# Graph convolution in one pass: chunked late columns, partial sums in SBUF, three early column blocks

## The chip, the cores and the metric

The kernel runs on the 8 cores of one Trainium2 chip. Every core runs the same program; the graph convolution (the stage that is changed) is computed in full by each core from its own copy of the inputs in device memory. The metric is the device time of the slowest core in microseconds (us). A core has TensorE (PE), whose weight loads are a row of their own (PEld), VectorE (DVE), ScalarE (ACT), GpSimd (POOL) and SyncE (SP), which here only starts DMAs. Each engine works through its own queue in order and waits at semaphores for the others.

## What is computed

A network of two layers over 3327 nodes with 256 features. Its first step is a graph convolution with a dense adjacency matrix:

```python
D = jnp.sum(adj, axis=1)
d_inv_sqrt = jnp.power(D + 1e-09, -0.5)
adj_norm = adj * d_inv_sqrt[:, None] * d_inv_sqrt[None, :]
h = adj_norm @ x            # x: the layer-normed input, 3327 x 256
out = jax.nn.relu(h @ W.T + b)
# x = x + out
```

A mixer of tokens, a graph attention that needs the largest value of each row of `adj`, and a second mixer follow. They are the same code before and after.

## The kernel before

All of it is in `stage_gcn` (L166 to L475), called from `two_layers`. Nodes are padded to 26 tiles of 128 (NT). `X` holds the input, `xs` the layer-normed tokens times the inverse root of their degree. The transposed product h.T (256 features, as 2 halves c, by 3328 nodes) is summed over 26 tiles of source nodes; its columns are 6 blocks of 512 and one of 256. PSUM has 8 banks of 512 fp32 values a partition, all in the tile `acc`, so 4 blocks with 2 halves fill it.

**Sweep, tiles t = 0 to 25.** SP loads a row tile `gc_rows` (for degree and maximum, a ring of 3) and a column tile `gc_cols` of 4 x 512 columns (a ring of 4). ScalarE sums the rows with a copy that accumulates (L296) and takes the root (L299). VectorE forms degree (L413) and variance times degree (L415), the layer norm's moments (L406, L407), the scale (L420), the scaled tokens `gc_xs` (L421) and the rows' maximum (L423). TensorE multiplies in plain fp32 (L353): 8 products of 512 columns a tile, two records each in the trace.

**Late columns.** The other three blocks (512, 512, 256 columns) are multiplied after the sweep in split form. ScalarE rounds an operand to fp32r (`r_hi` L321, `xs_hi` L313), another engine forms the remainder (`r_lo` on VectorE L445, `xs_lo` on GpSimd L286), and TensorE adds three products, hi by lo, lo by hi, hi by hi (L386 to L388). They are taken a pair of tiles at a time, in rings of 3. ScalarE copies full blocks out of PSUM (`evacuate`, L309); between pairs TensorE multiplies a tile of 128 finished nodes by W (`project`, L369), and VectorE adds bias, relu and `X` (L454, L460) and the moments for the next layer norm (L433, L437).

The order around the change is written out by hand: the list `TURN` of pairs, and `token_of`, which says after which pair a token tile is projected.

```python
for n, k, i in TURN:
    if i + AHEAD < len(TURN):
        ring_low(*TURN[i + AHEAD])
    if i in token_of:
        token(token_of[i])
```

## Time and profile before

| what | us |
|---|---|
| median of 3 runs | 1455.28 (1451.27 to 1500.04) |
| profiled execution, time | 1454.58 |
| its span on the slowest core (core 7) | 1452.9 |
| PE busy, whole span | 1256.4 (86%) |
| DVE busy | 984.7 (68%) |
| ACT busy | 611.9 (42%) |
| POOL busy | 361.2 (25%) |
| L353, 416 records of plain products: busy, idle before them | 194.1, 52.1 |
| L423, 26 row maxima on DVE: busy | 93.9 |
| L296, 26 row sums on ACT: busy, idle before them | 77.4, 137.2 |

A line of the profile names source line, engine, operation and tiles, then busy time, the mean of one instruction, and the idle time of the engine just before it with what ended it. Times in a timeline count from the start of the span. Records of neighbouring matmuls overlap, so from start to start is what one of them costs in a row.

### The profile page before, as it was taken

Reading aid. Unit: us, or ns where it says so; the run is one execution under the profiler, and the core shown is the slowest. Engines: PE = TensorE matmul, PEld = TensorE weight load, DVE = VectorE, ACT = ScalarE, POOL = GpSimd, SP = SyncE. Lnnn points to the kernel's source line nnn. Section 1 sums busy time; section 2 is a strip of 40 time slices with the busy share of each in tenths; the row PEclk is TensorE's granted clock in tenths of the full one; section 3 lists DMA queues with packets and bytes.
Section 4 is the critical chain, followed back from the end, with each engine's and each line's share of the span. In section 5 each row is a group of like instructions: output and inputs, shape, how many; then the busy total and the mean of one; then the engine's idle time right before and its main releaser. Section 6 shows DMA issues by size and latency. Waiting matters only on the chain. (4 is left out here: it accounts for less than half of the span.)

```text
span 1452.9 us, 18384 instructions; the slowest of 8 cores (1444.5 to 1452.9 us)
## 1 busy us (share of the span) xinstructions
PE 1256.4 (86%) x6545; PEld 892.5 (61%) x6545; DVE 984.7 (68%) x1963; ACT 611.9 (42%) x929; POOL 361.2 (25%) x358
## 2 busy tenths in 40 slices
PE   4689888999699975976999999989689999999963
PEld 2234334888556653964999999966555554655533
DVE  2456565755578844555999999666578867788733
ACT  3233435432143212333977777626223344433432
POOL 0000002500000080652322322010113556335541
PEclk9999999999699965997999999999579999999985
DMA  9999999520400000003999999410000000000000
GB/s 287 316 341 336 341 337 321 171 77 22 144 1 1 1 1 0 1 19 50 195 202 180 173 165 182 84 55 1 10 1 1 1 1 1 2 1 1 1 1 12
DMA packets 45644, 146.55 MB, mean 101 GB/s; under 512 B 8169, under 2 KB 18696, under 8 KB 38897
## 3 DMA queue, kind: packets, MB, share of 16 engines
q1 hardware_dynamic: 32449, 101.06, 21.6%
q0 software_dynamic: 13104, 44.31, 16.8%
q8 instruction: 53, 0.87, 0.2%
q14 instruction: 38, 0.31, 0.1%
HBM read 144.93 MB, written 0.43 MB: 100 GB/s over the span
## 5 line engine op out<-in xcount | busy, mean ns | idle before, releaser
L353 PE MATMUL gc_acc<-gc_cols,gc_xs 128*128 128x512 f32 x416 | 194.1, 622 | 52.1 <-DVE gc_xs L421 41.2
L2193 POOL TENSOR_TENSOR X<-X 128x624 f32<-128x624 f32 (+12 forms) x124 | 161.1, 1299 | 170.4 <-ACT X L2342 169.5
L1396 PE MATMUL ga_acc<-h_hi,ga_e_lo 128*128 128x258 f32 (+1 forms) x676 | 194.6, 288 | 7.2 <-DVE ga_e_lo L1327 5.6
L1398 PE MATMUL ga_acc<-h_hi,ga_e_hi 128*128 128x258 f32 (+1 forms) x676 | 192.7, 285 | 0.0
L1397 PE MATMUL ga_acc<-h_lo,ga_e_hi 128*128 128x258 f32 (+1 forms) x676 | 192.4, 285 | 0.0
L353 PEld LDWEIGHTS gc_acc<-gc_cols,gc_xs 128*128 128x128 f32 x416 | 80.9, 199 | 164.5 <-issue 144.9
L2342 ACT ACTIVATE X<-at_psR 128x832 f32<-128x832 f32 (+6 forms) x132 | 97.5, 738 | 144.3 <-PE at_psR L2284 71.5
L296 ACT ACTIVATE gc_junk<-gc_rows 128x3328 bf16<-128x3328 f32 x26 | 77.4, 2977 | 137.2 <-DMA gc_rows<-in_adj 137.2
L1396 PEld LDWEIGHTS ga_acc<-h_hi,ga_e_lo 128*128 128x128 f32 (+1 forms) x676 | 129.1, 191 | 9.6 <-DVE ga_e_lo L1327 6.5
L1397 PEld LDWEIGHTS ga_acc<-h_lo,ga_e_hi 128*128 128x128 f32 (+1 forms) x676 | 129.3, 191 | 0.0
L1398 PEld LDWEIGHTS ga_acc<-h_hi,ga_e_hi 128*128 128x128 f32 (+1 forms) x676 | 129.0, 191 | 0.0
L1316 DVE SCALAR_TENSOR_TENSOR ga_ring<-ga_ab,f 128x512 f32<-128x512 f32 (+1 forms) x182 | 120.6, 706 | 3.2 <-ACT ga_ab L1259 3.2
L1327 DVE TENSOR_TENSOR ga_e_lo<-ga_ring,ga_e_hi 128x1024 fp32r<-128x1024 f32 (+1 forms) x91 | 103.8, 1142 | 22.4 <-ACT ga_e_hi L1275 22.3
L1269 ACT ACTIVATE ga_ring<-ga_ring,f 128x512 f32<-128x512 f32 (+1 forms) x182 | 114.7, 678 | 0.0
L2381 DVE TENSOR_REDUCE at_mx<-at_psR 104x2 f32<-104x832 f32 x96 | 94.8, 1020 | 25.1 <-PE at_psR L2260 24.5
L1275 ACT ACTIVATE ga_e_hi<-ga_ring 128x1024 fp32r<-128x1024 f32 (+1 forms) x91 | 91.1, 1001 | 39.0 <-PE ga_acc L1398 34.6
L2294 PE MATMUL at_psO<-X,v 128*64 128x416 f32 (+12 forms) x528 | 106.5, 484 | 0.8 <-DVE at_oT L2409 0.8
L1242 POOL DMA_DIRECT2D ga_ring<-in_adj_blocks x78 | 67.3, 863 | 159.3 <-DVE ga_ring L1316 159.3
L2260 PE MATMUL at_psR<-k_hi,at_q_hilo 128*104 128x416 f32 x320 | 91.7, 389 | 17.6 <-DVE at_mx L2381 8.9
L423 DVE TENSOR_REDUCE amax<-gc_rows 128x1 f32<-128x3327 f32 x26 | 93.9, 3612 | 0.0
L286 POOL TENSOR_TENSOR gc_xs_lo<-gc_xs,gc_xs_hi 128x256 fp32r<-128x256 f32 x26 | 26.7, 1064 | 244.5 <-PE gc_acc L353 244.5
L2274 PE MATMUL at_psR<-at_q_hi,k_lo 128*128 128x416 f32 (+12 forms) x264 | 79.0, 381 | 3.5 <-DVE at_mx L2381 1.7
(353 smaller groups left out, 2367.6 us busy)
## 6 DMA issues: line engine op xcount, KB each, us to landing
gc_rows<-in_adj SPq DMA_DIRECT2D x26, 1664.0 KB, 16.5
ga_ring<-in_adj_blocks POOLq DMA_DIRECT2D x78, 512.0 KB, 7.9
gc_cols<-in_adjT SPq DMA_DIRECT2D x26, 1024.0 KB, 19.3
...
```

The lines of the kernel that those rows point to most:

```text
L353: ins = pe.matmul(acc[:, b, c, :], xs[:, t, c * P:(c + 1) * P], cols[:, t % COLS, b * BLK:(b + 1) * BLK], start=(t == 0), stop=(t == NT - 1))
L423: dve.tensor_reduce(amax[:, t:t + 1], rows[:, t % ROWS, 0:N], AX.X, ALU.max).then_inc(max_ready, 1)
L1269: ins = act.activation(pair_in_ring(k, w)[:, j, :], pair_in_ring(k, w)[:, j, :], ACT.Exp, bias=f20[:, 2 * k + j:2 * k + j + 1])
L1316: ins = dve.scalar_tensor_tensor(pair_in_ring(k, w)[:, j, :], ab[:, b % 2, 0, 0:w], f28[:, t:t + 1], ab[:, b % 2, 1, 0:w], ALU.add, ALU.max)
L1327: dve.tensor_tensor(e_lo[:, n % HALVES, :, 0:w], pair_in_ring(k, w), e_hi[:, n % HALVES, :, 0:w].bitcast(F32), ALU.subtract).then_inc(lo_r ...
L1396: pe.matmul(to, lo, h_hi[0:r, 2 * k + j, :], start=(k + j == 0), stop=False)
L1397: pe.matmul(to, hi, h_lo[0:r, 2 * k + j, :], start=False, stop=False)
L1398: ins = pe.matmul(to, hi, h_hi[0:r, 2 * k + j, :], start=False, stop=last)
L2193: eng.tensor_tensor(to, to, got, ALU.add).then_inc(done, 1)
L2294: ins = pe.matmul(experts(psO[lanes[l], 0:COLS])[:, :, off:QB], v1[:, t, (2 * hp + l) * D:(2 * hp + l + 1) * D], experts(pt[:, g % PTS, l, ...
L2342: act.activation(pt[:, g % PTS, :, 0:w], psR[:, SLOT_OF["score", g] % SLOTS, :, 0:w], ACT.Exp).then_inc(e_ready, 1)
L2381: dve.tensor_reduce(mx[0:QB, u % UB, :, e, c:c + 1].rearrange("p l o -> p (l o)"), got, AX.X, ALU.max).then_inc(p1_read, 1)
```

## The change

The two phases become one pass. The early columns are 3 blocks of 512 (6 PSUM banks), still in plain fp32, 6 products a tile. The late columns are now four blocks, three of 512 and the last of 256, and are done in **units**: one block over a chunk of 4 tiles (7 chunks, the last of 2 tiles), 28 units in all. Each is summed in the two PSUM banks left, and its partial sum is taken out into `gc_late` in SBUF: copied for the first chunk by ScalarE (`take_first`), added for the others by VectorE (`take`). Unit s-4 is multiplied after the plain products of tile s, units 21 to 27 behind the last tile, each with 3 token tiles projected behind it and the last with 8. A unit is loaded with two DMAs (one in the last chunk) from `in_adj_blocks` or `in_adj_tail`, laid out in such blocks, into a ring of 2, and rounded (`unit_high`) and subtracted (`unit_low`) in two halves.

The low part of the tokens goes from GpSimd to VectorE (`tokens_low`). `xs` is a ring of 4 tiles, its rounded parts a ring of 10. The row maximum is in two halves. The moments for the first layer norm are taken in groups of tiles (`STATS_IN`), those for the next come from two accumulating ScalarE passes a token tile (`sums`) and three small operations at the end.

```diff
+WIDE_EARLY = 3 * BLK
+GCN_CHUNKS = [4, 4, 4, 4, 4, 4, 2]
+GCN_FIRST = [sum(GCN_CHUNKS[:g]) for g in range(len(GCN_CHUNKS) + 1)]
+GCN_UNITS = [(g, b) for g in range(len(GCN_CHUNKS)) for b in range(4)]
+GCN_LATE = [(b * BLK, BLK if b < 3 else TAIL) for b in range(4)]
+LATE_COLS = NP - WIDE_EARLY
+GCN_AFTER = {s: [s - 4] for s in range(4, 24)} | {24: [20]}
+GCN_END = [(21, range(0, 3)), (22, range(3, 6)), (23, range(6, 9)), (24, range(9, 12)), (25, range(12, 15)),
+           (26, range(15, 18)), (27, range(18, NT))]
...
-    ROWS, COLS = 3, 4
-    PAIRS = NT // 2
...
+    ROWS, COLS, RAW, HALF, XS, XR = 3, 4, 2, 2, 4, 10
...
-                        sp.wait_ge(max_ready, t - ROWS + 1)
-                        sp.wait_ge(sum_ready, t - ROWS + 1)
+                        sp.wait_ge(max_ready, 2 * (t - ROWS + 1))
...
+                def load_unit(n):
+                    g, b = GCN_UNITS[n]
+                    k0, k1, w = GCN_FIRST[g] // 2, GCN_FIRST[g + 1] // 2, GCN_LATE[b][1]
+                    src = adj_blocks[3 + b, k0:k1] if b < 3 else adj_tail[k0:k1]
+                    if n >= RAW:
+                        sp.wait_ge(u_lo_ready, 2 * (n - RAW + 1))
+                    for k in range(k1 - k0):
+                        ins = sp.dma_start(raw[:, n % RAW, 2 * k:2 * k + 2, 0:w], src[k]
+                                           ).then_inc(raw_loaded[n % RAW], 16)
...
+                for s in range(NT):
+                    if s + 3 < NT:
+                        load_rows(s + 3)
+                    if s + 3 < NT:
+                        load_cols(s + 3)
+                    if s == 8:
                         sp.dma_start(w_sb[:, :, :], wT.rearrange("(c p) o -> p c o", p=P)).then_inc(w_loaded, 16)
                         sp.dma_start(b_sb[:, :], row_on_all(bias)).then_inc(w_loaded, 16)
-                for n, k, i in TURN:
-                    c0, w = LATE[n]
-                    if n:
-                        sp.wait_ge(r_lo_ready, i - PAIRS + 1)
-                    sp.dma_start(ring[:, k, :, 0:w], src[:, k, :, c0:c0 + w]).then_inc(late_loaded[k], 16)
+                    if s >= 2:
+                        load_unit(s - 2)
+                for n in range(NT - 2, LAST_UNIT):
+                    load_unit(n)
...
-                pool.wait_ge(block_full, 4)
-                for t in range(NT):
-                    pool.wait_ge(x_hi_ready, t + 1)
-                    pool.tensor_tensor(xs_lo[:, t, :], xs[:, t, :], xs_hi[:, t, :].bitcast(F32),
-                                       ALU.subtract).then_inc(x_lo_ready, 1)
...
+                def tokens_high(t):
+                    act.wait_ge(xs_ready, t + 1)
+                    if t >= XR:
+                        act.wait_ge(unit_full, 2 * units_before_chunk((t - XR) // 4 + 1))
+                    act.activation(xs_hi[:, t % XR, :], xs[:, t % XS, :], ACT.Copy).then_inc(x_hi_ready, 1)
+                def unit_high(n, half):
+                    w = GCN_LATE[GCN_UNITS[n][1]][1]
+                    pairs = [GCN_CHUNKS[GCN_UNITS[v][0]] // 2 for v in range(n % RAW, n + 1, RAW)]
+                    if half == 0:
+                        act.wait_ge(raw_loaded[n % RAW], 16 * sum(pairs))
+                        if n >= HALF:
+                            act.wait_ge(unit_full, 2 * (n - HALF + 1))
+                    js = halves(n)[half]
+                    act.activation(u_hi[:, n % HALF, js, 0:w], raw[:, n % RAW, js, 0:w],
+                                   ACT.Copy).then_inc(u_hi_ready, 1)
...
+                def take_first(n):
+                    c0, w = GCN_LATE[GCN_UNITS[n][1]]
+                    for c in range(DC):
+                        act.wait_ge(unit_full, 2 * n + c + 1)
+                        act.activation(late[:, c, c0:c0 + w], acc[:, 3, c, 0:w], ACT.Copy).then_inc(unit_taken, 1)
+                def sums(t):
+                    act.wait_ge(x_done, t + 1)
+                    if t:
+                        act.wait_ge(x_summed, 2 * t - 1)
+                    act.activation(scrap[:, 0, :], X[:, t, :], ACT.Copy, accum_out=total[:, t:t + 1]).then_inc(x_summed, 1)
+                    if t:
+                        act.wait_ge(x_summed, 2 * t)
+                    act.activation(scrap[:, 1, :], X[:, t, :], ACT.Square,
+                                   accum_out=square[:, t:t + 1]).then_inc(x_summed, 1)
...
+                for s in range(NT - 1):
+                    n = s - 3
+                    if s + 2 < NT:
+                        square_root(s + 2)
+                    if 0 <= n:
+                        unit_high(n, 0)
+                    if 1 <= n <= 4:
+                        take_first(n - 1)
+                    if s + 3 < NT:
+                        row_sum(s + 3)
+                    if 0 <= n:
+                        unit_high(n, 1)
+                    if s + 2 < NT:
+                        tokens_high(s + 2)
...
+                for n, tokens in GCN_END:
+                    if 23 <= n + 2 < LAST_UNIT:
+                        for half in range(2):
+                            unit_high(n + 2, half)
+                    for t in tokens:
+                        if t:
+                            sums(t - 1)
+                sums(NT - 1)
...
+                def unit(n):
+                    g, b = GCN_UNITS[n]
+                    w = GCN_LATE[b][1]
+                    parts = halves(n)
+                    pe.wait_ge(x_lo_ready, GCN_FIRST[g + 1])
+                    for c in range(DC):
+                        if n:
+                            pe.wait_ge(unit_taken, 2 * (n - 1) + c + 1)
+                        for half, js in enumerate(parts):
+                            if c == 0:
+                                pe.wait_ge(u_lo_ready, 2 * n + half + 1)
+                            for j in range(js.start, js.stop):
+                                t = GCN_FIRST[g] + j
+                                hi, lo, to = u_hi[:, n % HALF, j, 0:w], u_lo[:, n % HALF, j, 0:w], acc[:, 3, c, 0:w]
+                                x_hi, x_lo = xs_hi[:, t % XR, c * P:(c + 1) * P], xs_lo[:, t % XR, c * P:(c + 1) * P]
+                                pe.matmul(to, x_hi, lo, start=j == 0, stop=False)
+                                pe.matmul(to, x_lo, hi, start=False, stop=False)
+                                ins = pe.matmul(to, x_hi, hi, start=False, stop=j == parts[1].stop - 1)
+                        ins.then_inc(unit_full, 1)
...
+                for s in range(NT):
+                    early(s)
+                    for n in GCN_AFTER.get(s, []):
+                        unit(n)
+                for n, tokens in GCN_END:
+                    unit(n)
+                    for t in tokens:
+                        project(t)
...
+                def tokens_low(t):
+                    dve.wait_ge(x_hi_ready, t + 1)
+                    dve.tensor_tensor(xs_lo[:, t % XR, :], xs[:, t % XS, :], xs_hi[:, t % XR, :].bitcast(F32),
+                                      ALU.subtract).then_inc(x_lo_ready, 1)
+                def row_max(t, half):
+                    c0, c1 = (0, NP // 2) if half == 0 else (NP // 2, N)
+                    dve.tensor_reduce(top2[:, half, t:t + 1], rows[:, t % ROWS, c0:c1], AX.X, ALU.max).then_inc(max_ready, 1)
+                def unit_low(n, half):
+                    w, js = GCN_LATE[GCN_UNITS[n][1]][1], halves(n)[half]
+                    dve.wait_ge(u_hi_ready, 2 * n + half + 1)
+                    if n >= HALF:
+                        dve.wait_ge(unit_full, 2 * (n - HALF + 1))
+                    dve.tensor_tensor(u_lo[:, n % HALF, js, 0:w], raw[:, n % RAW, js, 0:w], u_hi[:, n % HALF, js, 0:w].bitcast(F32),
+                                      ALU.subtract).then_inc(u_lo_ready, 1)
+                def take(n):
+                    c0, w = GCN_LATE[GCN_UNITS[n][1]]
+                    for c in range(DC):
+                        dve.wait_ge(unit_full, 2 * n + c + 1)
+                        if n < 8:
+                            dve.wait_ge(unit_taken, 2 * 4)
+                        dve.tensor_tensor(late[:, c, c0:c0 + w], late[:, c, c0:c0 + w], acc[:, 3, c, 0:w],
+                                          ALU.add).then_inc(unit_taken, 1)
...
+                for s in range(NT - 1):
+                    n = s - 3
+                    if n >= 5:
+                        take(n - 1)
+                    if s + 2 < NT:
+                        degree(s + 2)
+                    if s + 2 < NT:
+                        scaled(s + 2)
+                    if s + 2 < len(STATS_IN):
+                        statistics(STATS_IN[s + 2])
+                    if n >= 0:
+                        unit_low(n, 0)
+                    if s + 2 < NT:
+                        row_max(s + 2, 0)
+                        tokens_low(s + 2)
+                    if n >= 0:
+                        unit_low(n, 1)
+                    if s + 2 < NT:
+                        row_max(s + 2, 1)
+                dve.wait_ge(max_ready, 2 * NT)
+                dve.tensor_tensor(amax[:, :], top2[:, 0, :], top2[:, 1, :], ALU.max)
+                dve.wait_ge(dsq_ready, 1)
+                dve.reciprocal(dinv[:, :], dsq[:, :]).then_inc(dinv_ready, 1)
+                for half in range(2):
+                    unit_low(22, half)
+                dve.wait_ge(dinv_ready, 1)
+                dve.wait_ge(w_loaded, 32)
+                for n, tokens in GCN_END:
+                    if 23 <= n + 2 < LAST_UNIT:
+                        for half in range(2):
+                            unit_low(n + 2, half)
+                    take(n)
+                    for t in tokens:
+                        token(t)
+                token(NT)
+                dve.wait_ge(x_summed, 2 * NT)
+                link(dve.tensor_scalar(mv1[:, :, 0], total[:, :], 1.0 / DM, None, ALU.mult))
+                link(dve.tensor_tensor(mean2[:, :], mv1[:, :, 0], mv1[:, :, 0], ALU.mult))
+                link(dve.scalar_tensor_tensor(mv1[:, :, 1], square[:, :], 1.0 / DM, mean2[:, :], ALU.mult, ALU.subtract))
```

`early` (L396) is the product loop of before with 3 blocks instead of 4, and it counts `tile_used`; `degree`, `scaled`, `row_sum` and `square_root` hold the operations of before. `GCN_AFTER` gives unit s-4 for tiles 4 to 24.

VectorE's queue in the sweep before, one tile from degree to row maximum (`gc_sum` counts ScalarE's row sums, `gc_root` its roots):

```order
L413 TENSOR_SCALAR gc_deg<-gc_part 128x1 [waits gc_sum,gc_rows_loaded0]
L415 SCALAR_TENSOR_TENSOR gc_vd<-gc_mv,gc_deg 128x1 [waits gc_deg_ready]
L406 BN_STATS gc_stats<-X 128x6 [waits gc_x_loaded1]
L407 BN_AGGR gc_mv<-gc_stats 128x2 [waits gc_chain]
L420 RECIPROCAL gc_scale<-gc_root 128x1 [waits gc_root,gc_chain]
L421 TENSOR_SCALAR gc_xs<-X,gc_mv,gc_scale 128x256 [waits gc_chain]
L423 TENSOR_REDUCE amax<-gc_rows 128x1
```

The same queue in the changed kernel, one step with a unit of 512 columns, from its `take` on (`gc_unit_full` counts TensorE's finished unit halves c, `gc_u_hi_ready` and `gc_x_hi_ready` ScalarE's rounded parts):

```order
L528 TENSOR_TENSOR gc_late<-gc_late,gc_acc 128x512 [waits gc_unit_full] x2
L487 TENSOR_SCALAR gc_deg<-gc_part 128x1 [waits gc_sum]
L489 SCALAR_TENSOR_TENSOR gc_vd<-gc_mv,gc_deg 128x1 [waits gc_deg_ready]
L495 RECIPROCAL gc_scale<-gc_root 128x1 [waits gc_root]
L498 TENSOR_SCALAR gc_xs<-X,gc_mv,gc_scale 128x256 [waits gc_tile_used,gc_chain]
L518 TENSOR_TENSOR gc_u_lo<-gc_raw,gc_u_hi 128x1024 [waits gc_unit_full,gc_u_hi_ready]
L510 TENSOR_REDUCE gc_top<-gc_rows 128x1
L504 TENSOR_TENSOR gc_xs_lo<-gc_xs,gc_xs_hi 128x256 [waits gc_x_hi_ready]
L518 TENSOR_TENSOR gc_u_lo<-gc_raw,gc_u_hi 128x1024 [waits gc_unit_full,gc_u_hi_ready]
L510 TENSOR_REDUCE gc_top<-gc_rows 128x1
```

A wait for TensorE's unit now stands ahead of degree and variance, and the tokens' low part, with a wait for ScalarE, between the two halves of the unit.

ScalarE's queue in the sweep before (two tiles):

```order
L299 ACTIVATE gc_root<-gc_vd 128x1 [waits gc_vd_ready]
L296 ACTIVATE gc_junk,gc_part<-gc_rows 128x3328 [waits gc_sum,gc_rows_loaded0]
L299 ACTIVATE gc_root<-gc_vd 128x1 [waits gc_vd_ready]
L296 ACTIVATE gc_junk,gc_part<-gc_rows 128x3328 [waits gc_sum,gc_rows_loaded1]
```

and in the changed kernel, one step and the first two operations of the next (`gc_vd_ready` counts VectorE's products of variance and degree, `gc_raw_loaded` a unit's DMAs):

```order
L312 ACTIVATE gc_root<-gc_vd 128x1 [waits gc_vd_ready]
L330 ACTIVATE gc_u_hi<-gc_raw 128x1024 [waits gc_unit_full,gc_raw_loaded1]
L306 ACTIVATE gc_rows,gc_part<-gc_rows 128x3328 [waits gc_rows_loaded2]
L330 ACTIVATE gc_u_hi<-gc_raw 128x1024
L319 ACTIVATE gc_xs_hi<-gc_xs 128x256 [waits gc_unit_full,gc_xs_ready]
L312 ACTIVATE gc_root<-gc_vd 128x1 [waits gc_vd_ready]
L330 ACTIVATE gc_u_hi<-gc_raw 128x1024 [waits gc_unit_full,gc_raw_loaded0]
```

The row sum of the next tile stands between the halves of a unit, and the tokens' rounded part behind the second.

TensorE's queue before has 8 plain products a tile and nothing between tiles:

```order
L353 MATMUL gc_acc<-gc_cols,gc_xs 128x512 [waits gc_xs_ready,gc_cols_loaded0]
L353 MATMUL gc_acc<-gc_cols,gc_xs 128x512 x7
L353 MATMUL gc_acc<-gc_cols,gc_xs 128x512 [waits gc_xs_ready,gc_cols_loaded1]
L353 MATMUL gc_acc<-gc_cols,gc_xs 128x512 x7
```

and now, one tile with the first half of its unit and the first product of the second half (`gc_u_lo_ready` counts VectorE's low parts, `gc_unit_taken` the partial sums taken out):

```order
L403 MATMUL gc_acc<-gc_cols,gc_xs 128x512 [waits gc_xs_ready,gc_cols_loaded0]
L403 MATMUL gc_acc<-gc_cols,gc_xs 128x512 x5
L433 MATMUL gc_acc<-gc_u_lo,gc_xs_hi 128x512 [waits gc_u_lo_ready,gc_unit_taken,gc_x_lo_ready]
L434 MATMUL gc_acc<-gc_u_hi,gc_xs_lo 128x512
L435 MATMUL gc_acc<-gc_u_hi,gc_xs_hi 128x512
L433 MATMUL gc_acc<-gc_u_lo,gc_xs_hi 128x512
L434 MATMUL gc_acc<-gc_u_hi,gc_xs_lo 128x512
L435 MATMUL gc_acc<-gc_u_hi,gc_xs_hi 128x512
L433 MATMUL gc_acc<-gc_u_lo,gc_xs_hi 128x512 [waits gc_u_lo_ready]
```

The split products, which stood behind the sweep, now stand behind each tile, with a wait for each half.

## Rows read from the trace of the kernel before

**Rows 1.** Timeline of VectorE at the stage's end: start us, us, engine, line, operation.

```profile
367.80 0.30 DVE L437 BATCH_NORM_AGGREGATE mv<-gc_stats 128x2 f32<-128x6 f32 x2
```

**Rows 2.** Busy time by stretch: start to end us, length, engines, granted clock, DMA share, GB/s.

```profile
0.00:40.00 40.00, 18.10 (x32) 7.50 (x32) 13.51 (x23) 12.38 (x11) 0.94 (x7) 0.96 0.90 277
40.00:240.00 200.00, 169.84 (x370) 70.94 (x371) 112.54 (x160) 75.37 (x70) 0.00 (x0) 0.96 1.00 337
...
245.40:363.00 117.60, 114.26 (x566) 96.48 (x564) 72.62 (x132) 46.37 (x70) 26.75 (x26) 0.99 0.36 106
```

**Rows 3.** DMA issues of the page: tile, count, KB each, median us to landing.

```profile
gc_rows<-in_adj SPq DMA_DIRECT2D x26, 1664.0 KB, 16.5
...
gc_cols<-in_adjT SPq DMA_DIRECT2D x26, 1024.0 KB, 19.3
```

**Rows 4.** Timeline of TensorE: three tiles and the first split product, idle time in brackets.

```profile
181.88 7.11 PE L353 MATMUL gc_acc<-gc_cols,gc_xs 128*128 128x512 f32 x16 [1.38 <-DVE gc_xs L421]
...
198.81 1.89 PE L353 MATMUL gc_acc<-gc_cols,gc_xs 128*128 128x512 f32 x2 [1.89 <-DVE gc_xs L421]
...
248.93 0.47 PE L386 MATMUL gc_acc<-gc_r_lo,gc_xs_hi 128*128 128x512 f32 x1 [2.73 <-ACT gc_hT L309]
```

**Rows 5.** Timeline of TensorE: every third split product, and two projections.

```profile
255.42 0.40 PE L386 MATMUL gc_acc<-gc_r_lo,gc_xs_hi 128*128 128x512 f32 x1
...
256.11 0.39 PE L386 MATMUL gc_acc<-gc_r_lo,gc_xs_hi 128*128 128x512 f32 x1
...
359.03 0.28 PE L386 MATMUL gc_acc<-gc_r_lo,gc_xs_hi 128*128 128x256 f32 x1
...
359.39 0.28 PE L386 MATMUL gc_acc<-gc_r_lo,gc_xs_hi 128*128 128x256 f32 x1
...
363.99 1.99 PE L369 MATMUL gc_acc<-gc_w,gc_hT 128*128 128x256 f32 x8 [0.84 <-ACT gc_hT L309]
```

**Rows 6.** Instructions by form, several stretches: count, busy us, mean ns, idle before.

```profile
L445 DVE TENSOR_TENSOR gc_r_lo<-gc_ring,gc_r_hi 128x1024 fp32r<-128x1024 f32 x17 | 20.4, 1199 | 5.1 <-ACT gc_r_hi L321 5.1
...
L445 DVE TENSOR_TENSOR gc_r_lo<-gc_ring,gc_r_hi 128x1024 fp32r<-128x1024 f32 x6 | 9.6, 1622 | 8.3 <-ACT gc_r_hi L321 8.3
...
L321 ACT ACTIVATE gc_r_hi<-gc_ring 128x1024 fp32r<-128x1024 f32 x26 | 27.4, 1061 | 48.2 <-PE gc_acc L388 48.2
L313 ACT ACTIVATE gc_xs_hi<-gc_xs 128x256 fp32r<-128x256 f32 x26 | 8.9, 423 | 4.1 <-DVE amax L423 4.1
L321 ACT ACTIVATE gc_r_hi<-gc_ring 128x512 fp32r<-128x512 f32 x13 | 8.2, 633 | 19.6 <-PE gc_acc L388 19.6
L309 ACT ACTIVATE gc_hT<-gc_acc 128x512 f32<-128x512 f32 x12 | 6.1, 595 | 0.0
...
L454 DVE SCALAR_TENSOR_TENSOR gc_y<-gc_acc,gc_dinv,gc_b 128x256 f32<-128x256 f32 x26 | 12.6, 483 | 29.9 <-PE gc_acc L369 29.9
...
L613 DVE TENSOR_TENSOR sl_lg<-sl_psL,sl_bias 128x512 f32<-128x512 f32 x16 | 11.1, 691 | 7.0 <-PE sl_psL L562 7.0
```

**Rows 7.** Timeline of ScalarE and VectorE: row sum of tile 4, then tile 11's chain.

```profile
59.41 2.98 ACT L296 ACTIVATE gc_junk<-gc_rows 128x3328 bf16<-128x3328 f32 x1 [4.78 <-DMA gc_rows<-in_adj]
...
120.12 2.98 ACT L296 ACTIVATE gc_junk<-gc_rows 128x3328 bf16<-128x3328 f32 x1 [5.06 <-DMA gc_rows<-in_adj]
...
123.01 0.18 ACT L296 ACTIVATION_READ_ACCUMULATOR gc_junk<-gc_rows 128x1 f32 x1
...
123.30 0.15 DVE L413 TENSOR_SCALAR gc_deg<-gc_part 128x1 f32<-128x1 f32 x1 [3.75 <-ACT gc_junk L296]
...
123.68 0.20 ACT L299 ACTIVATE gc_root<-gc_vd 128x1 f32<-128x1 f32 x1 [0.49 <-DVE gc_vd L415]
...
124.76 3.61 DVE L423 TENSOR_REDUCE amax<-gc_rows 128x1 f32<-128x3327 f32 x1
```

**Rows 8.** Busy time by stretch, columns as in rows 2: the granted clock.

```profile
181.00:190.00 9.00, 7.29 (x17) 3.17 (x18) 5.93 (x11) 3.27 (x3) 0.00 (x0) 1.00 1.00 340
...
198.80:201.00 2.20, 2.19 (x3) 1.00 (x4) 2.20 (x1) 0.00 (x0) 0.00 (x0) 0.54 1.02 344
...
249.90:253.60 3.70, 3.70 (x11) 2.85 (x10) 1.54 (x1) 3.70 (x12) 3.70 (x5) 0.54 0.99 290
```

More of the change, by code:

```diff
@@ L282, in _, with row_sum @@
                                    pattern=[[-1, P]], channel_multiplier=1).then_inc(ident_ready, 1)
[L283 to L287 removed]
             @block.scalar
             def _(act):
[L292 removed]
+                def row_sum(t):
@@ new lines, in _ @@
+                act.wait_ge(max_ready, 2 * NT)
+                act.activation(dsq[:, :], deg[:, :], ACT.Sqrt).then_inc(dsq_ready, 1)
+                for half in range(2):
+                    unit_high(22, half)
+                for b in range(3):
+                    evacuate(b)
+                for n, tokens in GCN_END:
[5 more added lines that the diff above has]
+                            sums(t - 1)
@@ L360, in _, with whole @@
-                pe.wait_ge(w_loaded, 32)
-                def project(t):
-                    b, s = t // SUB, t % SUB
-                    pe.wait_ge(hT_ready, max((b + 1) * DC, 4 * DC))
+                    first, last = t == 0, t == NT - 1
+                    def whole(b, c):
+                        return pe.matmul(acc[:, b, c, :], xs[:, t % XS, c * P:(c + 1) * P],
+                                         cols[:, t % COLS, b * BLK:(b + 1) * BLK], start=first, stop=last)
+                    if last:
+                        for b in range(3):
+                            for c in range(DC):
+                                ins = whole(b, c)
+                            ins.then_inc(block_full, 1)
+                    else:
+                        for c in range(DC):
+                            for b in range(3):
+                                ins = whole(b, c)
+                        ins.then_inc(tile_used, 1)
@@ L400, in _, with statistics, degree @@
                 link = Linker(dve, chain)
[L402 to L411 removed]
+                def statistics(tiles):
+                    if not tiles:
+                        return
+                    last = tiles[-1]
+                    dve.wait_ge(x_loaded[[last < b for a, b in PIECES].index(True) if last < NT - 1 else 2],
+                                32 if last >= PIECES[2][0] else 16)
+                    for t in tiles:
+                        ins = dve.bn_stats(stats[:, t, :], X[:, t, :])
+                    link(ins)
+                    for t in tiles:
+                        ins = dve.bn_aggr(mv[:, t, :], stats[:, t, :])
+                    link(ins)
+                def degree(t):
                     dve.wait_ge(sum_ready, t + 1)
```

248 lines of the change are left out of this document (84 added, 164 removed).

## Prediction

> **What bounds the kernel now.** I read first where the stage ends, then the windows of the slowest core, then the timeline of one tile. The change touches only the graph convolution, which ends at 368.1 us of the 1452.9 us span with the last row statistics [rows 1]; the code behind it stays. Up to 245.4 us the sweep runs at the pace of the transfers: from 40 to 240 us the DMA engines are busy all the time at 337 GB/s, while VectorE works 112.5 and ScalarE 75.4 of 200 us [rows 2]. A tile takes 2.75 MB (1664 KB of rows, 1024 KB of columns [rows 3]), so 8.2 us. From 245.4 to 363.0 us TensorE is busy 114.3 of 117.6 us and the DMA engines only a third [rows 2]. Two stages with different limits follow each other, and the change lays them over each other.
>
> **What the overlap could give.** Per tile the new sweep loads 1664 KB, 768 KB of early columns and a unit of 1 MB or 0.5 MB: 3.54 or 3.01 MB, 10.5 or 8.9 us at 337 GB/s, 10.1 in the mean. TensorE needs six plain products, 6/8 of 7.11 us, so 5.3 [rows 4], taken as 5.2 without the drain, and one unit of 24 split products. Three of these take 0.69 us at 512 columns and 0.36 at 256 [rows 5], so a unit is 5.5 or 2.9 us, a step 10.7 or 8.1. VectorE has 3.6 + 0.9 + 0.4 + 2.4 + 1.4 = 8.7 us a step, ScalarE 3.2 + 0.2 + 2.1 + 0.4 = 5.9 [rows 6, 7]. No engine is far above the others; what is left is the order in which they wait for each other.
>
> **The round trip in one step.** Let T be the end of a unit on TensorE. Take a 512-wide unit after another one, in the queues shown above. VectorE takes the second half of the partial sum out of PSUM: starts 0.25 after T, 0.7 us (691 ns for 512 elements from PSUM [rows 6]). Degree and variance product end about 0.35 later, ScalarE's root 0.25 later, at T+1.55 (the same steps start at 123.30 and end at 123.88 [rows 7]). ScalarE rounds half 0 (1.0 from start to start, 1.06 alone [rows 6]), sums the next tile's rows, 3.1 us with the read-out [rows 7], then rounds half 1 (1.0) and the tokens (0.42 [rows 6]): T+7.05. VectorE stands at the tokens' low part, which waits for that last result, so the low part of half 1, queued behind it, runs from T+7.4 to T+8.6 (1.2 us [rows 6]). TensorE resumes at T+8.75; its next plain products and half 0 ended at T+6.6, so it **stands still for 2.15 us**. The other 18 of 24 products take 4.1 us: the next T is **12.9 us** on. The same sum gives 12.6 after a 256-wide unit and 9.6 for a 256-wide unit (halves 0.6 and 0.7, products 2.15): 12.0 in the mean, above the 10.1 of the DMA. What is late is the unit's second half, behind a row sum and a token pair of another tile.
>
> The low part costs 1.20 us with GpSimd silent and 1.62 with GpSimd at work [rows 6]; I take 1.20, since GpSimd has nothing left to do here. With 1.62 the 20 steps would be 8 us longer. The Trainium skill (SBUF — State Buffer, "SBUF: two separate sides") says that GpSimd and a VectorE operation with two SBUF inputs hold a shared port by turns, each alone. The trace agrees (1622 against 1199 ns); by that rule the loss leaves with the GpSimd work.
>
> **The sweep.** Unit 0's second half stands behind the sum of row tile 6. Up to those rows 21.1 MB are loaded; 277 GB/s give 11.1 MB by 40 us and 337 GB/s follow [rows 2], so 70 us. The sum of row tile 4 starts at 59.41 [rows 7], where its 16.1 MB count to 55, so 4 us are added: 74. Then 3.1 + 1.0 + 0.4 + 0.4 + 1.2 + 0.2 + 4.1 give T0 = 84.5. For units 1 to 4 ScalarE itself takes the sums out (595 ns [rows 6]) ahead of the row sum, without VectorE's turn: 11.1, 11.1, 8.2, 10.9, together 41.3. Units 5 to 7: 12.9, 12.9, 9.6; then three times 12.6, 12.9, 12.9, 9.6; together 179.4. Unit 20 has no row sum ahead of it: 11.1. T20 = 316.3; the last plain products add 5.2: 321.5 us, against 245.4 before.
>
> **The tail.** Seven units are left, with 26 token tiles of 0.9 us on TensorE (two in 1.99 us with the drain [rows 5]). Unit 21 ends at 327.0. After a unit ScalarE rounds two halves (0.6 each), VectorE forms the low parts, takes the sum (1.4), and only then reads the first token tile (0.48 [rows 6]): 4.2 us after T. The third projection waits for that read and ends at T+5.1, where 2.7 us would do. Next unit ends: 337.6, 345.6, 352.9, 360.7, 367.7, 372.2 (units 5.5, 2.9, three times 2.75, 1.4; waits shorter where halves are small). These waits are 11 us together. The last eight tiles end on ScalarE: two passes with read-out each, 0.6 us a pass, 10.8 us for nine tiles, begun 1.9 us after the last unit, and 0.5 for three small VectorE operations: **385.4 us**, against 368.1. That bn_stats and bn_aggr (0.6 us a tile) leave VectorE gives nothing, since ScalarE's passes take longer. TensorE's work falls by 8.8 us (52 plain products of 0.857 less, 156 split ones of 0.229 more), and that lies inside the stalls.
>
> **The clock.** TensorE's granted clock is 0.54 in 198.8 to 201.0 and in 249.9 to 253.6 and 1.00 in 181 to 190 [rows 8]; ahead of these TensorE stood 1.89, 2.73 and 1.38 us [rows 4]. At 0.54, 2.2 and 3.7 us lose 1.0 and 1.7 us. The forecast has 11 stalls of about 2.15 us in the sweep and 4 of 1.9 to 2.5 in the tail, so the bounds are 0 and 1.7 each, 0 and 25 in all. I take half of the middle price, 0.7 each, 11 us, since part of a slow stretch falls on plain products that have 2 us to spare. The Trainium skill (TensorE: Matmul & The Clock Gate, "HAM oscillation — how this bites in real kernels") tells of waits of 3 to 5 us before each tile that put every tile on the low clock. By it, these shorter stalls would be free and the time 1472; the row at 198.8 says that 1.89 us can be enough.
>
> **Sum.** The profiled execution took 1454.6 us, 0.7 below the median of 1455.3. 1454.6 + 17.3 + 11 = **1483 us**, 1.9% above it. Faster and slower mean 2% here (1426 and 1484 us), about what a measurement of this kernel can tell from no change.
>
> **Rivals.**
> 1. *The stalls cost the full clock price* (slower): 15 times 1.7 are 25 us, 1497. It decides from 0.8 us a stall on. For it: 2.15 us is nearer to 1.89 and 2.73, both followed by the low clock, than to 1.38. Against: the slow stretch may fall on the plain products. Chance 0.42.
> 2. *The loop goes at the DMA's pace* (no change): if the wait behind the row sum is absorbed, 20 intervals of 10.1 us put T20 at 286.5, 30 us earlier: 1442. For it: the sweep runs at the DMA's pace today [rows 2]. Against: today nothing that waits for TensorE stands ahead of the next root in VectorE's queue. Chance 0.10.
> 3. *The overlap gives all that it is laid out for* (faster): that pace, no 11 us of waits in the tail, and a sweep start 5 us earlier, 1426 or less. Nothing in the rows lets the tail go without VectorE. Chance 0.05.
>
> The forecast case has 0.43, its own range is 1470 to 1490. Slower by over 2%: rival 1 and a little of the forecast case, 0.45. Within 2%: the rest of it and rival 2, 0.50. Faster: 0.05. The range 1455 to 1505 takes in both bounds of the clock, the 1.62 us low part and half the way to rival 2.
>
> **What would show it.** Right: unit ends 12 us apart in the mean over units 5 to 19; TensorE idle 2 us a step ahead of half 1, released by its low part; VectorE idle ahead of the tokens' low part, released by ScalarE; DMA share near 0.85 in the sweep; last plain product at 322 to 335; ScalarE's passes last, at 385 to 397. Wrong: DMA share 1.00 and unit ends 10.1 apart (rival 2); a granted clock under 0.85 through the sweep (rival 1); TensorE idle under 1 us a step, which would mean that I misread which queue holds up which.

## The result and the profile after

| | kernel before | changed kernel |
|---|---|---|
| time, median (range) | 1452.6 us (1451.3 to 1455.3) | 1464.4 us (1462.8 to 1465.5) |
| ratio, 95% interval | 1 | **1.0077 [1.0061, 1.0093]** |
| profiled span, slowest core | 1452.9 us | 1461.4 us |
| last row statistics of the stage end | 368.1 us | 378.6 us |

In some executions of any kernel the cores of one die show a lower granted clock and the time is longer; all times, ranges and ratios here leave those out, and with them the two medians are 1454.5 and 1464.5 us.

The change costs 11 us, 0.8%. The stage accounts for it: it ends 10.5 us later, and what follows it takes 1084.8 us before and 1082.8 after. The direction and the shape of the forecast hold, the size doesn't: 11 us against 28.

The changed kernel's windows, with the columns of [rows 2]:

```profile
40.00:80.00 40.00, 24.11 (x42) 10.52 (x42) 28.02 (x72) 16.19 (x18) 0.00 (x0) 0.73 0.97 308
80.00:120.00 40.00, 38.33 (x133) 24.50 (x134) 26.30 (x36) 21.46 (x30) 0.00 (x0) 0.93 0.96 317
120.00:160.00 40.00, 36.13 (x121) 21.81 (x119) 26.77 (x36) 18.17 (x22) 0.00 (x0) 1.00 0.95 316
160.00:200.00 40.00, 35.38 (x127) 22.55 (x128) 27.91 (x37) 16.10 (x18) 0.00 (x0) 1.00 0.86 291
...
280.00:320.00 40.00, 37.73 (x134) 23.16 (x133) 28.64 (x40) 19.43 (x27) 0.00 (x0) 1.00 0.48 168
80.00:280.00 200.00, 181.37 (x632) 112.96 (x633) 137.39 (x184) 91.59 (x111) 0.00 (x0) 0.99 0.91 305
```

The transfers no longer set the pace alone: 305 GB/s at a share of 0.91 where [rows 2] had 337 at 1.00. No engine is full either; TensorE has 181 of 200 us. And the granted clock is 1.00 from 120 to 320 us. The forecast had put 11 stalls with a clock price there.

What ended the idle time, from 80 to 316 us (engine, line, releaser: total us, times, longest):

```profile
ACT gc_root L312 <- DVE gc_vd L489: 115.8, 20, 7.1
PEld gc_acc L403 <- issue: 50.3, 210, 0.2
DVE gc_xs_lo L504 <- ACT gc_xs_hi L319: 35.2, 20, 4.7
PEld gc_acc L433 <- DVE gc_u_lo L518: 31.3, 20, 5.0
DVE gc_late L528 <- PE gc_acc L435: 28.0, 17, 2.1
PE gc_acc L433 <- DVE gc_u_lo L518: 23.5, 17, 4.2
```

These are the waits that the forecast named: TensorE waits for the low part, VectorE at the tokens' low part waits for ScalarE, ScalarE's root waits for VectorE, and VectorE waits for the unit's end on TensorE. It is a circle with no engine to blame. One turn of it, first ScalarE, then VectorE, then TensorE (start us, us, engine, line, operation, idle time ahead). The unit's end T is 187.24, where the next plain products start:

```profile
188.41 0.20 ACT L312 ACTIVATE gc_root<-gc_vd 128x1 f32<-128x1 f32 x1 [7.03 <-DVE gc_vd L489]
188.52 1.04 ACT L330 ACTIVATE gc_u_hi<-gc_raw 128x1024 fp32r<-128x1024 f32 x1
189.47 2.97 ACT L306 ACTIVATE gc_rows<-gc_rows 128x3328 f32<-128x3328 f32 x1
192.34 0.18 ACT L306 ACTIVATION_READ_ACCUMULATOR gc_rows<-gc_rows 128x1 f32 x1
192.43 1.04 ACT L330 ACTIVATE gc_u_hi<-gc_raw 128x1024 fp32r<-128x1024 f32 x1
193.38 0.40 ACT L319 ACTIVATE gc_xs_hi<-gc_xs 128x256 fp32r<-128x256 f32 x1
...
187.43 0.69 DVE L528 TENSOR_TENSOR gc_late<-gc_late,gc_acc 128x512 f32<-128x512 f32 x1 [2.03 <-PE gc_acc L435]
...
189.59 1.23 DVE L518 TENSOR_TENSOR gc_u_lo<-gc_raw,gc_u_hi 128x1024 fp32r<-128x1024 f32 x1 [0.33 <-ACT gc_u_hi L330]
190.74 1.88 DVE L510 TENSOR_REDUCE gc_top<-gc_rows 128x1 f32<-128x1664 f32 x1
193.81 0.43 DVE L504 TENSOR_TENSOR gc_xs_lo<-gc_xs,gc_xs_hi 128x256 fp32r<-128x256 f32 x1 [1.19 <-ACT gc_xs_hi L319]
194.15 1.22 DVE L518 TENSOR_TENSOR gc_u_lo<-gc_raw,gc_u_hi 128x1024 fp32r<-128x1024 f32 x1
...
187.24 5.31 PE L403 MATMUL gc_acc<-gc_cols,gc_xs 128*128 128x512 f32 x12
...
195.42 0.50 PE L433 MATMUL gc_acc<-gc_u_lo,gc_xs_hi 128*128 128x512 f32 x1 [1.48 <-DVE gc_u_lo L518]
...
199.63 0.59 PE L403 MATMUL gc_acc<-gc_cols,gc_xs 128*128 128x512 f32 x1
```

TensorE resumes at T+8.18 and the next plain products start at 199.63: 12.4 us. The forecast had T+8.75 and 12.9.

From 316 us to the end of the stage, the waits, and the last operations behind the sums, which answer to [rows 1]:

```profile
DVE gc_u_lo L518 <- ACT gc_u_hi L330: 20.7, 5, 7.0
ACT gc_xs L351 <- DVE X L541: 17.9, 8, 3.3
ACT gc_u_hi L330 <- PE gc_acc L435: 12.9, 5, 5.4
...
PE gc_acc L453 <- DVE gc_xs L537: 9.2, 5, 2.2
...
377.97 0.18 DVE L592 TENSOR_SCALAR mv<-gc_total 128x26 f32<-128x26 f32 x1 [1.44 <-ACT gc_xs L354]
...
378.41 0.19 DVE L594 SCALAR_TENSOR_TENSOR mv<-gc_square,gc_mean 128x26 f32<-128x26 f32 x1
```

The first of TensorE's five waits in this stretch is followed by products at the lower clock level, 0.43 us apart instead of 0.23, eight of them and 1.6 us longer in all:

```profile
326.35 1.10 PE L453 MATMUL gc_acc<-gc_w,gc_rows 128*128 128x256 f32 x4 [2.23 <-DVE gc_xs L537]
...
328.22 0.63 PE L433 MATMUL gc_acc<-gc_u_lo,gc_xs_hi 128*128 128x512 f32 x1
328.64 0.63 PE L434 MATMUL gc_acc<-gc_u_hi,gc_xs_lo 128*128 128x512 f32 x1
```

### The profile page after: what moved, and what is told of

The parts are those of the page before. It is cut to its first block and busy times, and to the rows that moved or that the text cites. A ratio compares the mean times of both kernels' runs of the same rounds, so it can differ in the third digit from the quotient of the medians.

```text
span 1461.4 us, 18651 instructions; the slowest of 8 cores (1454.9 to 1461.4 us)
## 1 busy us (share of the span) xinstructions
PE 1249.8 (86%) x6597; PEld 901.2 (62%) x6597; DVE 1020.7 (70%) x2032; ACT 643.5 (44%) x1050; POOL 334.5 (23%) x332
## 5 line engine op out<-in xcount | busy, mean ns | idle before, releaser
L403 PE MATMUL gc_acc<-gc_cols,gc_xs 128*128 128x512 f32 x312 | 147.8, 626 | 32.7 <-DVE gc_xs L498 23.4
L1516 PEld LDWEIGHTS ga_acc<-h_hi,ga_e_lo 128*128 128x128 f32 (+1 forms) x676 | 128.5, 190 | 10.6 <-DVE ga_e_lo L1447 7.5
L403 PEld LDWEIGHTS gc_acc<-gc_cols,gc_xs 128*128 128x128 f32 x312 | 62.0, 201 | 105.1 <-issue 92.9
L433 PE MATMUL gc_acc<-gc_u_lo,gc_xs_hi 128*128 128x512 f32 (+1 forms) x208 | 89.5, 430 | 29.0 <-DVE gc_u_lo L518 29.0
L510 DVE TENSOR_REDUCE gc_top<-gc_rows 128x1 f32<-128x1664 f32 (+1 forms) x52 | 97.7, 1878 | 0.1
L306 ACT ACTIVATE gc_rows<-gc_rows 128x3328 f32<-128x3328 f32 x26 | 77.2, 2969 | 37.2 <-DMA gc_rows<-in_adj 37.2
L660 POOL MEMSET sl_xn<- 128x26 f32 x1 | 0.1, 143 | 378.0 <-POOLq L78 378.0
## 6 DMA issues: line engine op xcount, KB each, us to landing
gc_rows<-in_adj SPq DMA_DIRECT2D x26, 1664.0 KB, 10.6
```

The costliest lines, as they stand in the source:

```text
L403: return pe.matmul(acc[:, b, c, :], xs[:, t % XS, c * P:(c + 1) * P], cols[:, t % COLS, b * BLK:(b + 1) * BLK], start=first, stop=last)
L510: dve.tensor_reduce(top2[:, half, t:t + 1], rows[:, t % ROWS, c0:c1], AX.X, ALU.max).then_inc(max_ready, 1)
L1516: pe.matmul(to, lo, h_hi[0:r, 2 * k + j, :], start=(k + j == 0), stop=False)
```

## The experiments

Every kernel is the changed kernel with the edit shown, two of them with several of these edits together. Ratios are to the kernel before on the same chip. The theory is the round trip: ScalarE's row sum and the tokens' pair stand ahead of the second low part. Its rivals are the transfers, the clock, and GpSimd at VectorE's side.

### The second low part taken out from behind the tokens

In the sweep both halves' high parts stand together on ScalarE, and both low parts together on VectorE. The same work is done.

```
                     if 0 <= n:
                         unit_high(n, 0)
+                        unit_high(n, 1)
...
                         row_sum(s + 3)
-                    if 0 <= n:
-                        unit_high(n, 1)
...
                     if n >= 0:
                         unit_low(n, 0)
+                        unit_low(n, 1)
                     if s + 2 < NT:
                         row_max(s + 2, 0)
                         tokens_low(s + 2)
-                    if n >= 0:
-                        unit_low(n, 1)
```

> ScalarE rounds both halves of a unit before the next row sum, and VectorE forms both low parts before the row maximum and the tokens' low part; nothing else. Round-trip theory: the unit's second half is ready about 4.5 us after the end of the last unit, before TensorE asks for it at 6.5, so TensorE no longer stands still; intervals of units 5 to 20 fall from 12.4 / 9.05 / 12.15 us to TensorE's own 10.7 / 8.1 / 10.7 (12 long and 4 short, 161 us in place of 182.8), held up a little by the DMA's 10.1 in the mean. 18 to 23 us less, 1436 to 1447 on the median of the changed kernel's 1464.5. Rival (the transfers set the pace of the new sweep already): under 3 us. Rival (order is free, hand-over latency alone costs): under 5 us.

Measured: 1440.1 us (1439.5 to 1448.4), ratio 0.990 [0.988, 0.992]. Its window shows TensorE full and the transfers near full:

```profile
80.00:280.00 200.00, 198.99 (x712) 125.23 (x711) 151.20 (x211) 106.80 (x128) 0.00 (x0) 1.00 0.97 326
```

TensorE's waits for low parts fall from 23.5 us to 0.8. The order of two queues, and nothing in the amount of work, held the sweep. That alone is worth 24 us, within what was expected, and the rival of the transfers is out.

### The last units' low parts behind the tokens

Only VectorE's order at the end is changed.

```
                 for n, tokens in GCN_END:
-                    if 23 <= n + 2 < LAST_UNIT:
-                        for half in range(2):
-                            unit_low(n + 2, half)
                     take(n)
                     for t in tokens:
                         token(t)
+                    if 23 <= n + 2 < LAST_UNIT:
+                        for half in range(2):
+                            unit_low(n + 2, half)
```

> Behind the sweep VectorE takes the partial sum and finishes the three token tiles first and forms the low parts for the unit after the next behind them. If the waits of TensorE in the tail (9.2 us in five waits for the first token tile's read, and its weight loads) come from the low parts ahead in VectorE's queue: 5 to 10 us less, 1455 to 1460. If ScalarE's passes or the projections themselves set the tail: under 2 us.

Measured: 1452.5 us (1451.1 to 1455.2), ratio 0.9987 [0.9977, 0.9997]. The sweep ends as in the changed kernel (last unit of the sweep at 312.4 against 311.6), and the stage's last operations move from 378.0 to 367.0:

```profile
366.96 0.18 DVE L592 TENSOR_SCALAR mv<-gc_total 128x26 f32<-128x26 f32 x1 [1.44 <-ACT gc_xs L354]
```

So the tail's order cost 12 us, more than the 5 to 10 expected. The trace tells what they were: TensorE's five waits of 9.2 us together, about 0.2 us at the start behind each of them, and the 1.6 us of the lower clock behind the first. Rounds of 12.15, 7.75, 7.12, 7.66 and 6.91 us become 8.10, 5.50, 5.41, 5.38 and 5.38. The forecast had counted 11 us of waits here.

### Both orders

> Both edits. They touch different stretches, so the gains should add: 25 to 32 us less than the changed kernel, 1433 to 1440, which would be 1 to 1.5% below the kernel before. If the transfers become the bound in the sweep, e1 alone shows it and this one falls short by the same amount.

Measured: 1428.9 us (1426.9 to 1441.2), ratio 0.984 [0.978, 0.990]. 24 and 12 us add up, as two waits in different stretches should. The expected 1433 to 1440 lay above it, since the tail's part had been put too low. The stage's last operations are at 343.9:

```profile
80.00:280.00 200.00, 195.40 (x704) 123.41 (x703) 149.54 (x206) 103.43 (x122) 0.00 (x0) 1.00 0.99 331
```

TensorE's 195 us and a DMA share of 0.99 stand in one window: this is the overlap that the change is laid out for. What the sweep still waits for now and then is the transfers. From 120 to 180 us ScalarE stands 10.7 us ahead of its row sums for rows, the longest time 3.1, and three 512-wide rounds there last 11.7 to 12.7 us instead of 10.64.

### The early columns loaded once

The plain products of later tiles reuse the first four column buffers: 22 of 26 loads of 768 KB are left out, so the sums of the early columns are not those of the reference.

```
-                    if s + 3 < NT:
+                    if s + 3 < COLS:
                         load_cols(s + 3)
...
-                    pe.wait_ge(cols_loaded[t % COLS], (t // COLS + 1) * 16)
+                    pe.wait_ge(cols_loaded[t % COLS], 16)
```

> The early columns are loaded for the first four tiles only and used again for the others, so 22 of 26 loads of 768 KB are gone (the output is not the reference's). Round-trip theory: unit intervals stay at 12.4 / 9.05 / 12.15 us, the stage may start a few us earlier in its first tiles where the transfers are late (0 to 5 us), DMA share in the sweep falls from 0.9 to 0.7. Rival (DMA sets the pace): 3.54 MB a step become 2.75, the intervals fall by about 2 us each, 30 us and more in all.

Measured: 1462.5 us (1460.1 to 1469.0), ratio 1.0055 [1.0015, 1.0096].

```profile
80.00:280.00 200.00, 182.93 (x635) 113.52 (x635) 136.01 (x186) 92.63 (x112) 0.00 (x0) 0.99 0.75 233
```

The rate falls from 305 to 233 GB/s, the rounds stay at 12.4, 9.07 and 12.2 us, and the time is 2 us lower, with ratios whose intervals overlap. In its rounds the changed kernel doesn't wait for its transfers.

### The tokens' low part on GpSimd

```
# GpSimd
+                for t in range(NT):
+                    pool.wait_ge(x_hi_ready, t + 1)
+                    pool.tensor_tensor(xs_lo[:, t % XR, :], xs[:, t % XS, :], xs_hi[:, t % XR, :].bitcast(F32),
+                                       ALU.subtract).then_inc(x_lo_ready, 1)
# VectorE
                         dve.wait_ge(tile_used, t - XS + 1)
+                        dve.wait_ge(x_lo_ready, t - XS + 1)
...
                         row_max(s + 2, 0)
-                        tokens_low(s + 2)
```

> The low part of the tokens goes back to GpSimd, the rest stays as in the changed kernel. Theory (round trip, the second low part of a unit waits on VectorE behind tokens' low part, 0.65 us from the end of row max 0 to the end of tokens' low part's wait and work minus what overlaps): if GpSimd's operation disturbs nothing, the second low part is ready some 0.65 us earlier in each of the 20 rounds, intervals 12.4 to about 11.8, time about 1464.5 - 13 = 1452. Rival (VectorE is slowed by GpSimd's work at its side, as in the kernel before, where the low part took 1.62 us against 1.20 here and two of them stand in a round): +0.8 us per round at most against -0.65, so 1464 to 1468. The duration of the low part in the trace, 1.20 or more, tells them apart.

Measured: 1452.8 and 1452.9 us, 12 below the changed kernel; with two runs there is no interval. By form, from 160 to 280 us (count, busy us, mean ns, idle ahead):

```profile
L517 DVE TENSOR_TENSOR gc_u_lo<-gc_raw,gc_u_hi 128x1024 fp32r<-128x1024 f32 x18 | 22.1, 1225 | 11.4 <-ACT gc_u_hi L334 11.4
...
L301 POOL TENSOR_TENSOR gc_xs_lo<-gc_xs,gc_xs_hi 128x256 fp32r<-128x256 f32 x11 | 15.0, 1367 | 105.3 <-ACT gc_xs_hi L323 105.3
```

And one meeting of the two:

```profile
188.66 1.23 DVE L517 TENSOR_TENSOR gc_u_lo<-gc_raw,gc_u_hi 128x1024 fp32r<-128x1024 f32 x1 [0.89 <-ACT gc_u_hi L334]
189.01 1.46 POOL L301 TENSOR_TENSOR gc_xs_lo<-gc_xs,gc_xs_hi 128x256 fp32r<-128x256 f32 x1 [10.31 <-ACT gc_xs_hi L323]
```

VectorE's low part stays at 1225 ns (1222 in the changed kernel). GpSimd's mean of 1367 ns mixes two cases: begun 0.35 us inside a low part of 1.23 us it takes 1.46 us, inside one of 0.69 us it takes 0.93, and beside none of them, as in the first tiles of this run, 0.72. Both times it ends 0.58 us behind VectorE's. It is GpSimd's operation, begun second, that grows, and nothing waits for it. The round goes from 12.4 to 11.8 and TensorE's stall from 1.48 to 0.85.

### A row sum over 256 columns

The row sum for the degree takes 256 of its 3328 columns, so the degrees are not those of the reference.

```
-                    act.activation(rows[:, t % ROWS, :], rows[:, t % ROWS, :], ACT.Copy,
+                    act.activation(rows[:, t % ROWS, 0:256], rows[:, t % ROWS, 0:256], ACT.Copy,
```

> The row sum for the degree goes over 256 of its 3328 columns, so degrees are not those of the reference: that part of the computation is left out. Theory (round trip through ScalarE): the row sum of 2.97 us stands between the root and the read that releases the second half's high part; with it gone, ScalarE is at tokens' high part about 2.7 us earlier, and the second low part is bound by the chain on VectorE alone (low 0, row max 0, tokens' low part, low 1), ready about 1.2 us earlier: 512-intervals 12.4 to about 11.2, 256-intervals 9.05 to about 8, time 1464.5 - 19 = 1445. Rival (the first half's chain or the transfers set the interval): no change, 1462 to 1466.

Measured: 1445.4 us, with 1442.6 to 1449.8 in seven runs and 1459.3 in the profiled one, ratio 0.9945 [0.9911, 0.9980]. Rounds are read from its trace, whose clock is 1.00 there: 11.13 us for a 512-wide unit and 8.01 for a 256-wide one, against 12.4 and 9.05. TensorE's stall falls to 0.20. VectorE's chain now sets the round:

```profile
221.50 1.23 DVE L518 TENSOR_TENSOR gc_u_lo<-gc_raw,gc_u_hi 128x1024 fp32r<-128x1024 f32 x1 [0.33 <-ACT gc_u_hi L330]
222.64 1.88 DVE L510 TENSOR_REDUCE gc_top<-gc_rows 128x1 f32<-128x1664 f32 x1
224.44 0.42 DVE L504 TENSOR_TENSOR gc_xs_lo<-gc_xs,gc_xs_hi 128x256 fp32r<-128x256 f32 x1
224.77 1.22 DVE L518 TENSOR_TENSOR gc_u_lo<-gc_raw,gc_u_hi 128x1024 fp32r<-128x1024 f32 x1
```

The 1.19 us that VectorE stood ahead of the tokens' low part are gone. So the row sum sits in the circle, as forecast, yet only 1.3 of its 3 us are on the path: below it lies row max on VectorE.

### Longer stalls on purpose: is there a clock price?

A copy by ScalarE of 704 elements a row is put ahead of the tokens' high part from unit 4 on; a second kernel has 1408.

```
                         unit_high(n, 1)
+                    if s + 2 < NT and n >= 4:
+                        if n >= 6:
+                            act.wait_ge(padded, n - 5)
+                        act.activation(pad[:, n % 2, :, :], X[:, 0:4, 0:176], ACT.Copy).then_inc(padded, 1)
                     if s + 2 < NT:
                         tokens_high(s + 2)
```

> A copy of 704 elements per row by ScalarE (about 0.7 us) is added ahead of tokens' high part in 17 rounds. Theory (round trip, no price for the clock): tokens' high part, tokens' low part and the second low part come 0.7 us later each round, TensorE's stall goes from 1.5 to 2.2 us, time 1464.5 + 17 x 0.7 = 1476. Rival (the clock term of the prediction is right for stalls of 2.15 us, as forecast there): granted clock under 1.00 in stretches of the sweep and 0.7 us more for each of 15 stalls, 1487.

> The same with a copy of 1408 elements (about 1.35 us). Theory without a price for the clock: stalls of about 2.9 us, time 1464.5 + 17 x 1.35 = 1487. Rival (the clock falls after such stalls, as it did after those of 2.7 us in the kernel before at the full price of 1.66 us each): 25 us more, 1512, and the granted clock of the sweep's middle 0.90 or less instead of 1.00.

Measured: 1484.2 us, ratio 1.019 [1.013, 1.025], and 1494.8 us, ratio 1.026 [1.019, 1.032]. Both lie between their two expectations. The windows of the kernel with 704:

```profile
120.00:160.00 40.00, 34.44 (x106) 21.70 (x105) 24.31 (x33) 15.65 (x20) 0.00 (x0) 0.91 0.88 283
160.00:200.00 40.00, 34.47 (x118) 21.26 (x116) 25.13 (x34) 19.97 (x25) 0.00 (x0) 0.96 0.85 274
200.00:240.00 40.00, 32.31 (x111) 20.02 (x110) 25.72 (x36) 18.05 (x23) 0.00 (x0) 0.96 0.84 267
```

And its TensorE around two stalls of the same length:

```profile
150.44 0.69 PE L439 MATMUL gc_acc<-gc_u_lo,gc_xs_hi 128*128 128x512 f32 x1 [2.17 <-DVE gc_u_lo L524]
150.93 0.63 PE L440 MATMUL gc_acc<-gc_u_hi,gc_xs_lo 128*128 128x512 f32 x1
151.36 0.63 PE L441 MATMUL gc_acc<-gc_u_hi,gc_xs_hi 128*128 128x512 f32 x1
...
239.72 0.50 PE L439 MATMUL gc_acc<-gc_u_lo,gc_xs_hi 128*128 128x512 f32 x1 [2.17 <-DVE gc_u_lo L524]
240.05 0.40 PE L440 MATMUL gc_acc<-gc_u_hi,gc_xs_lo 128*128 128x512 f32 x1
240.29 0.40 PE L441 MATMUL gc_acc<-gc_u_hi,gc_xs_hi 128*128 128x512 f32 x1
```

At 150.93 the products follow each other by 0.43 us, the pace of the 1.2 GHz level, for some eight products; behind the stall that ends at 239.72 they go by 0.24. Between 120 and 317 us this kernel has 11 stalls of 1.9 to 2.4 us, and six of them are followed by such a stretch; of its five of 1.2 to 1.5 us none is. A round with one takes 14.7 us, a round without 13.1, so one costs 1.6 us, six about 10. The padding itself gives 0.7 us in each of 16 rounds, 11 in all; unit 20, with no row sum ahead of it, keeps its 10.9. Together that is 21, and units 4 to 20 take 21.0 us longer than in the changed kernel.

In the kernel with 1408, five of nine stalls of 2.5 to 2.8 us are followed by such a stretch, no larger a part, and so are the one of 1.81 and two of three of 2.05. Its granted clock from 80 to 280 us is 0.91:

```profile
80.00:280.00 200.00, 170.32 (x540) 107.27 (x540) 117.65 (x159) 96.02 (x111) 0.00 (x0) 0.91 0.86 269
```

Its 512-wide rounds without a low stretch take 13.67 us, 1.27 more than in the changed kernel, so 16 rounds of padding give 20 us. Units 4 to 20 take 33 us longer (the whole program 30), which leaves 13 for eight low stretches, again 1.6 each. The other seven cores bear the same out. No stall of 0.5 to 1.5 us is followed by a low stretch, neither the 128 of the changed kernel nor the 40 of the kernel with 704; of 88 stalls of 1.9 to 2.4 us there, 42 are. In the kernel with 1408 it is 28 of 85 of 2.4 to 3.0 us, yet all eight of 1.81.

### Both orders and GpSimd; two repeats

The kernel with both orders was run once more, beside one that also has the tokens' low part on GpSimd, and the changed kernel itself.

> Both changes of order alone, on the same chip as the other run: 1427 to 1431, ratio to the kernel before 0.98 to 0.985.

> Both changes of order (low parts of a unit one behind the other in the sweep; sums and tokens ahead of the low parts at the end), and the tokens' low part on GpSimd besides. Theory: with that order TensorE waited for low parts only 4.5 us in the whole sweep, and the tokens' low part stands behind the unit's low parts, so its move frees at most those 4.5 us: 1425 to 1429, against 1428.9 without it. Rival (GpSimd's part of 1.46 us is ready later than VectorE's of 0.43 us, and the split products wait for it): +1 us a round, up to 1440.

> The changed kernel itself, on the same chip: 1463 to 1466, ratio to the kernel before 1.006 to 1.009.

Measured: both orders 1427.1 us (1426.2 to 1429.7), ratio **0.982 [0.980, 0.983]**; with GpSimd 1426.2 us (1424.1 to 1428.6), ratio 0.980 [0.979, 0.982]; the changed kernel 1463.1 to 1466.5, ratio 1.007 [1.006, 1.009]. GpSimd's part, worth 12 us in the circle, is 1 us outside it, and the intervals overlap, so no gain is shown. The version to keep is the one with both orders.

## Why the prediction was right in kind and wrong in size

**The mechanism: right, shown.** That two stages are laid over each other and are then held by the order of their waits was the forecast's centre. The named waits are in the trace, the reordering of two queues takes them away, and the missing transfers change nothing. Rival 2 (the DMA's pace, 10.1 us a step, 1442) and rival 3 (full overlap, 1426) did not come: the mean from unit 4 to unit 20 is 11.4. Their times are those of the reordered kernels: 1440 with the sweep's order alone, where the mean is 10.1, and 1427 to 1429 with both orders. Most 512-wide rounds there last 10.64, which is TensorE's own work and not the transfers' pace.

**The round trip: mis-sized, 12.9 for 12.4.** From T, the tokens' high part ends at 6.54 (forecast 7.05), the second low part starts at 6.91 (7.4), TensorE resumes at 8.18 (8.75). The sum went by durations for the row sum and by rounded steps for the rest, but in the trace an instruction starts about 0.1 us before the one ahead of it in the same queue has ended: the high part of 1.04 us takes 0.95 from start to start where 1.0 was taken, the row sum with read-out 2.96 where 3.1 were. It is 0.18 us up to the end of the root, 0.33 from there to the end of the tokens' high part on ScalarE, and 0.06 behind it. The first half's products ended 0.1 us later than forecast besides, so the forecast's stall of 2.15 us was 1.48. The second half's products took 4.2 us and not 4.1. The sixteen rounds after unit 4 took 182.8 us and not 190.5, 7.7 us less.

**The clock term: +11 forecast, none measured in the sweep's rounds.** This is the step that failed most, and it failed through the one ahead of it. The padded kernel shows a price for stalls of about 2.2 us, the size that was forecast: 1.6 us for each of six low stretches, 0.9 a stall over the eleven. But the real stalls are 1.48, 1.22 and 0.79 us, one of 0.55, and none of the 16 after 120 us was followed by a low stretch. With [rows 4] and [rows 8] at hand (1.38 without, 1.89 with), the 0.67 us by which the stall was overstated carried it from one side to the other. The tail's waits were 1.3 to 2.2 us (forecast 1.9 to 2.5), and one of the five was followed by a low stretch, 1.6 us. Rival 1, the full clock price for every stall, did not come either.

The Trainium skill (TensorE: Matmul & The Clock Gate, "HAM oscillation — how this bites in real kernels") tells of waits of 3 to 5 us that put the engine on the low clock. The padded kernel shows that 1.9 to 2.4 us can be enough, in six of eleven cases. By that page the sweep's stalls would have been free, which came true for the changed kernel, though not for the padded ones.

**The start of the sweep: 3.1 us late (T0 87.6, forecast 84.5).** The row sum of tile 6 starts at 75.70 (forecast 74). Then TensorE, after 4.25 us of waiting, runs eight products at the low level, 1.6 us lost. The start is also where runs differ: in five profiled runs whose code is the same up to there, T0 lies between 85.0 and 89.8. Units 1 to 4 took 41.3 us, as forecast, but by luck: the first three are 0.2 us shorter each, the fourth 0.6 longer.

**The tail: within 2 us, of parts that offset each other.** Unit 20 to the end took 67.0 us (forecast 69.1). The waits ahead of third projections are 9.2 us (11), the low stretch adds 1.6 to the first, and the last unit ends 56.3 us after unit 20 (55.9). What follows, ScalarE's sums last as forecast, takes 10.7 us and not 13.2.

**The low part at 1.20 us: right** (1222 ns). Whether GpSimd's work at its side would have made it 1.62 depends on how it is placed: with one GpSimd operation a tile it stayed at 1225, while [rows 6] have 1622 beside 26 of them back to back. By the Trainium skill (SBUF — State Buffer, "SBUF: two separate sides") whichever of the two starts first holds the shared port to its end while the other waits. The trace agrees: VectorE's started 0.35 us earlier, and GpSimd's ended 0.58 us after it, beside 1.23 us of VectorE's work and beside 0.69.

**The sum.** 17.3 + 3.1 − 7.7 − 2.1 = 10.6 us for the stage (measured 10.5). Of the clock's 11 us two low stretches came, 1.6 us each, and they are in the 3.1 and the −2.1. 1454.6 + 10.6 = 1465, measured 1464.4.
